# A fused attention and FFN kernel on one core: the down product's closing matmul reads 128 rows, 64 of them zeros, instead of 64

## The diff under test

The closing matmul takes all 128 rows of both operands. The added products are zeros times finite weights. Waits, order and number of instructions stay.

```diff
                     pe.matmul(psO[:, 0:H], hT_x[:, :], wd_hi[:, KD - 1, :], start=False, stop=False)
-                    mm = pe.matmul(psO[:, 0:H], hT_lo[0:ODD, last], wd_hi[0:ODD, KD - 1, :], start=False, stop=True)
+                    mm = pe.matmul(psO[:, 0:H], hT_lo[:, last], wd_hi[:, KD - 1, :], start=False, stop=True)
                     mm.then_inc(down_done, 1)
```

## The program it belongs to

```python
q = (y @ Wq + bq) / sqrt(256);  k = y @ Wk + bk;  v = y @ Wv + bv
w = softmax(where(causal, q @ k.T, -inf))
x = layernorm(y + (w @ v) @ Wo + bo)
gate, up = fp4(x) @ fp4(w_gate).T, fp4(x) @ fp4(w_up).T
h = silu(gate) * up                       # 704 wide
out = layernorm(x + fp4(h) @ fp4(w_down).T)
```

## Baseline

| | |
|---|---|
| time, median of 3 runs | 2169.01 us (2166.86 to 2170.35) |
| the profiled execution: its time, its span | 2167.99 us, 2166.2 us |
| PE (TensorE matmul) busy | 2087.4 us, 96% of the span |
| VectorE (DVE), ScalarE (ACT), GpSimd (POOL) busy | 67%, 63%, 61% |
| mean granted TensorE clock | 0.986 of full speed |
| line 1153 | 128 matmuls, 384 ns each on average |
| line 1152 | 128 matmuls, 282 ns each on average |

### Its profile

One profiled execution on the slowest core, in us unless ns is written; L12 is line 12 of the kernel. 1 busy time (PEld: TensorE's weight loads), 2 busy tenths in 40 slices (PEclk: granted clock), 3 DMA queues, 4 the chain that ended last, 5 costly groups with the idle time before them and its releaser, 6 DMA issues.

```text
span 2166.2 us, 40102 instructions
## 1 busy us (share of the span) xinstructions
PE 2087.4 (96%) x14168; PEld 1939.2 (90%) x14168; DVE 1452.5 (67%) x3605; ACT 1362.6 (63%) x2757; POOL 1327.9 (61%) x1308
## 2 busy tenths in 40 slices
PE   4799999999999999999999999999999999999997
PEld 3699999999999999999989999999999999999986
DVE  7666667666677666766677665776667666776654
ACT  1466567665676657765576656766667665776553
POOL 3375558654686547765577654865468655676546
PEclk7899999999999999999999999999999999999998
DMA  2000000000000001000000000000000000000000
GB/s 79 11 20 17 14 25 26 22 22 12 23 28 22 22 8 27 24 25 19 21 26 25 12 22 22 26 25 22 12 22 25 26 22 8 26 25 22 12 12 24
DMA packets 59735, 47.80 MB, mean 22 GB/s; under 512 B 7633, under 2 KB 59282, under 8 KB 59538
## 3 DMA queue, kind: packets, MB, share of 16 engines
q1 hardware_dynamic: 59538, 45.25, 7.3%
HBM read 19.99 MB, written 16.78 MB: 17 GB/s over the span
## 4 chain that ended last, share of the span: by engine, by line
PE 83%; DVE 8%; ACT 4%; issue 3%; POOL 2%; DMA 0%; SPq 0%; ACTq 0%; POOLq 0%; DVEq 0%
PE psS L899 15%; PE psS L901 13%; PE psS L900 13%; PE psO L899 9%; PE psO L901 8%; PE psO L900 8%; PE psA L1039 3%; PE psA L1067 2%; PE psB L1039 2%; PE psO L1153 2%; PE psC L899 2%; PE psC L900 1%; PE psC L901 1%; PE psS L1097 1%; PE psB L1067 1%
## 5 line engine op out<-in xcount | busy, mean ns | idle before, releaser
L580 ACT ACTIVATE probs<-psS,exp_bias 128x128 f32<-128x128 f32 (+15 forms) x128 | 149.7, 1170 | 377.0 <-DVE exp_bias L824 377.0
L899 PE MATMUL psS<-wgu_hi,xT_hi 128*128 128x352 f32 x1024 | 341.8, 334 | 3.7 <-ACT probs L580 2.8
L899 PE MATMUL psO<-v_hi,pT_hi 128*128 128x256 f32 x1088 | 323.2, 297 | 16.2 <-DVE pT_lo L760 16.2
L900 PE MATMUL psS<-wgu_lo,xT_hi 128*128 128x352 f32 x1024 | 330.7, 323 | 0.0
L901 PE MATMUL psS<-wgu_hi,xT_lo 128*128 128x352 f32 x1024 | 330.4, 323 | 0.0
L493 POOL TENSOR_TENSOR xv<-xv,xp 128x256 f32<-128x256 f32 x128 | 94.3, 737 | 382.7 <-DVE xp L777 382.7
L487 POOL TENSOR_TENSOR ffn<-ffn 128x704 f32<-128x704 f32 x128 | 217.8, 1702 | 164.4 <-DVE ffn L777 164.4
L901 PE MATMUL psO<-v_hi,pT_lo 128*128 128x256 f32 x1088 | 307.4, 283 | 0.0
L900 PE MATMUL psO<-v_lo,pT_hi 128*128 128x256 f32 x1088 | 306.9, 282 | 0.0
L465 POOL TENSOR_TENSOR ffn<-ffn,hinv 128x704 f32<-128x704 f32 x128 | 177.7, 1388 | 165.4 <-DVE hinv L881 162.9
L869 DVE TENSOR_TENSOR ffn<-ffn,psS 128x704 f32<-128x704 f32 x128 | 113.6, 888 | 202.6 <-PE psS L901 182.0
(11 more groups left out here) (159 smaller groups left out, 6233.9 us busy)
## 6 DMA issues: line engine op xcount, KB each, us to landing
y_in<-in_L_attn_y_all SPq DMA_DIRECT2D x32, 512.0 KB, 4.4
out<-x SPq DMA_DIRECT2D x128, 128.0 KB, 1.9
hT_x<-hT_hi SPq DMA_DIRECT2D x256, 32.0 KB, 1.8
nx<-in_L_ffn_w_down SPq DMA_DIRECT2D x1, 704.0 KB, 6.9
ffn<-in_L_ffn_w_gate SPq DMA_DIRECT2D x1, 640.0 KB, 5.1
ffn<-in_L_ffn_w_up SPq DMA_DIRECT2D x1, 640.0 KB, 5.7
probs<-in_L_attn_Wq SPq DMA_DIRECT2D x1, 256.0 KB
probs<-in_L_attn_Wk SPq DMA_DIRECT2D x1, 256.0 KB
```

The costliest lines, as they stand in the source:

```text
L580: act.activation(probs[:, t % 2, 0:(i + 1) * P], psS[:, 0:(i + 1) * P], ACT.Exp, bias=exp_bias[:, t % 2:t % 2 + 1], accum_out=row_sum[:, t ...
L899: pe.matmul(dst, a_hi, b_hi, start=first, stop=False)
L900: pe.matmul(dst, a_hi, b_lo, start=False, stop=False)
```

## On the chip

The edit saved 1.8% of the run time.

| | before | after |
|---|---|---|
| time, median | 2169.68 us (4 runs, 2166.86 to 2170.81) | 2129.53 us (4 runs, 2128.80 to 2130.80) |
| profiled execution: time, span | 2167.99 us, 2166.2 us | 2129.84 us, 2128.1 us |
| mean granted TensorE clock | 0.986 | 0.986 |

The ratio is 0.9817 with a 95% interval of 0.98 to 0.9834: 40 us faster. The page counts the same number of instructions on every engine before and after.

A forecast was written before the change was run, and what follows sets the result against it. The prediction took TensorE to bound the kernel, with 83% of the chain that ended last. Of 50 us gained there, 10 would be lost to waits: 2169 - 40 = 2129 us, range 2116 to 2150 us.

The forecast's parts named there:

- Pauses as TensorE emptying its pipeline at the change of the row count: Around the step's 64-row matmul: starts 0.21, 0.31 and 0.23 us apart should become 0.12 us each with 128 rows.
- The added rows cost nothing: In the closing matmul: the added products run on rows of TensorE that stand idle, and should cost nothing.
- 50 us on TensorE's path, 0.39 us in each of 128 steps: At each step's end: 0.75 - 0.36 = 0.39 us given up on TensorE's path, 50 us over 128 steps.
- A fifth lost, mostly in the short steps: At each batch's start: later waits for VectorE's probabilities (16.2 us) and GpSimd's quantized rows (10.8 us) absorb 10 of 50 us.
- Less clock for a denser TensorE: Whole kernel: clock 0.96 instead of 0.986 adds some 56 us to TensorE, giving 2185 us; chance of slower 0.02.

## Review

### Why the prediction was right

**The main cause.** In the kernel before, one matmul of 64 rows stood among matmuls of 128 rows in each of 128 steps. TensorE went from 128 to 64 rows and back in every step, and at each of the two changes the next weight load was held back, to 0.21 and 0.31 us behind the start of the previous matmul, where it otherwise starts within 0.01 us of it and runs under it. That cost 0.39 us a step: from the 128-row matmul ahead of it to the second matmul of the next product it took 0.75 us, against 0.36 us with 128 rows throughout. The change took 2169.68 us to 2129.53 us, ratio 0.9817 (0.98 to 0.9834).

**Pauses as TensorE emptying its pipeline at the change of the row count: right.** The prediction read three long distances between starts (0.21, 0.31 and 0.23 us against 0.12) as the cost of going to 64 rows and back. With the 64-row matmul cut into two of 128 columns side by side, the kernel took 2174.72 us, only 7 us more than with one; with a 128-row matmul between the same two it took 2214.76 us, 40 us more for two further changes in each step. With 96 rows in place of 64 the kernel took 2131.83 us and showed 0.12 us between starts, so having fewer than 128 rows is not the cause. That the engine runs empty is borne out by the matmul behind: where a matmul of the attention product with 256 columns had really stood waiting for VectorE (34 times in the kernel before), the next one started 0.22 us behind it at the median, against 0.12 in steady flow, and the first 128-row matmul behind the 64-row one shows the same 0.23. The Trainium skill, "TensorEngine Tiling (Array Packing)", section Key Properties, says that changing the tiling mode drains the engine, and its section Available Configurations lists divisions of 64 and of 32 rows beside the whole 128; the traces agree, with the distances above for 64 rows and none for 96. A matmul of 32 rows was not run.

**The added rows cost nothing: right.** A 128-row load takes 0.19 us where the 64-row one took 0.18, and it runs under the previous matmul.

**50 us on TensorE's path, 0.39 us in each of 128 steps: right in the price, a little high in the count.** Only 122 of the 128 closing matmuls have a value product right behind them, which makes 48 us; from the last value product to the end the kernel took 78.1 us before and 78.2 after, so the other six gave nothing. In the steps of tiles 6 to 15 all of it reached the time: ten of them fell from 180.27 to 176.35 us.

**A fifth lost, mostly in the short steps: right in place, near in size with some luck, and wrong in one of its two causes.** The fifth was an estimate that the prediction did not work out from its rows; that it met the time within 1 us is luck in part. The loss stands in tiles 1 to 4 of each batch, where GpSimd is busy 87% of the time: four such steps took 47.97 us before and 47.82 after, a gain of 0.15 us out of 1.56, and the 28 of the last seven batches lost some 9 us. The prediction put the loss down to waits for VectorE's probabilities and for GpSimd's quantized rows. The first took nothing: 16.2 us before, 16.4 after. The second did: the distances from the value product to the matmul that reads GpSimd's rows grew by 5.8 us over the 28 steps, and that matmul now starts 0.06 us behind GpSimd's last operation on them in every one. In the first one's place stood another wait for VectorE, for its product of gate and up: it holds the value product of tile 2 and took 2.2 us in seven steps. With one GpSimd operation cut from 704 to 128 columns the change gained 0.71 us in four short steps in place of 0.15, and 43 us on the whole in place of 40: GpSimd holds back a part. What remains goes through VectorE as well: with the smaller work GpSimd waited 5.5 us for VectorE's rows in these four steps in place of 1.8, and TensorE's matmul still started 0.05 us behind GpSimd in three of them. That work on VectorE or ScalarE would free the rest is argued from these waits, not shown by a run.

**Less clock for a denser TensorE: did not happen.** The mean granted clock is 0.986 before and after.

### What to carry to other kernels

Read the distance between the starts of neighbouring matmuls, not the busy share: PE was 96% busy before and after, as the pauses were counted as busy, and the distances showed them. A 64-row remainder among 128-row products is worth padding with zero rows to 128 (here at no cost, since the padding was already there); where it must stay at 64 rows, put such matmuls next to one another (2174.72 us against 2214.76 with a 128-row matmul between them). A gain on the bottleneck engine counts only in the steps that it bounds, so price it step by step: here 0.39 us in the long steps and almost nothing in the short ones, a quarter of all.

### What the hardware showed that was not expected

A 96-row matmul among 128-row ones runs without a pause (0.12 us between starts), so zeros up to row 96 would have been enough. The matmul after the change back is late as well: not only the first 128-row matmul (0.31 us) but also the second (0.23 us against 0.12). That second distance does not belong to the row count alone. It stands behind every matmul of 256 columns that had waited for VectorE's probabilities, 0.22 us in all 34 cases, as here in the kernel after, where the row count does not change:

```profile
2041.08 0.39 PE L899 MATMUL psO<-v_hi,pT_hi 128*128 128x256 f32 x1 [0.97 <-DVE pT_lo L760]
2041.30 0.28 PE L900 MATMUL psO<-v_lo,pT_hi 128*128 128x256 f32 x1
```

A wait of TensorE thus lengthens the distance behind it as well, by 0.1 us that the idle column does not hold.
